# The first batch in sixteen steps by tile, its large loads on ScalarE's queue, and the second batch's first layernorm applied by ScalarE

## The chip, the cores and the metric

The kernel runs on one core of a Trainium2 chip. The metric is the device time of one execution in microseconds. A core has a matrix engine (TensorE, PE in the profile; its weight loads are PEld), VectorE (DVE), ScalarE (ACT), GpSimd (POOL) and SyncE (SP), which here only issues transfers. Sixteen DMA engines move data for all of them. An engine runs its instructions in the order in which they are written and waits on semaphores.

## What is computed

Eight batches of 512 rows of 512 numbers go through a gated cross-attention to 77 context rows and then through a gated feed-forward layer of 1536 hidden units with whole-number weights:

```python
x = x + jnp.tanh(g_xattn[0]) * _L0_xattn_ref(_layernorm(x, axis=-1), ctx_1024, ctx_1024, mask_Bx1xSxS2_ik1, ...)
x = x + jnp.tanh(g_ffn[0]) * _L0_ffn_ref(_layernorm(x, axis=-1), L0_ffn_w_gate, L0_ffn_w_up, L0_ffn_w_down)
```

In the attention, query, key and value are products with 512x512 matrices plus a bias, in 16 heads of 32; scores are masked, go through a softmax, weigh the values, and are projected by `Wo`. The feed-forward part is `silu(gate) * up`, then `down`.

## The kernel before

**Numbers in two halves.** Every float32 operand of a product is scaled by a power of two and split into a float16 high part (mostly by ScalarE) and the float16 rest (VectorE or GpSimd). The power comes from the largest magnitude in the tensor: VectorE reduces along the free axis (`largest`, `largest_weight`), TensorE spreads the result across partitions (`across`), VectorE takes the maximum and the scale (`weight_scales`). For the whole-number matrices `wg`, `wu`, `wd` the low part is needed only if a value is above 2048: VectorE (`low_integers`) and TensorE read a flag and branch on it. With the data at hand the low part is never used.

**Stages.** (1) Start: `x`, the weights and the context are loaded, the first batch is normalised, turned by DMA transposes, and the queries are made; keys of all batches are made from the context and stored to DRAM (`k_all`). (2) The first batch's attention, in 16 slots of `slots(0, False)`, four groups of four heads (`c` = 0 to 3), each of four row tiles (`t`). Between them the engines make the values of all batches and split the feed-forward weights, by the tables `V_STEPS`, `LARGEST_STEPS`, `SCALE_STEPS` and `SPLIT_STEPS`. (3) `project(0)`, the queries of batch 1 (`front(1, 0)`), and the first batch's second layernorm. (4) A loop over batches 1 to 6 in which the attention of batch b runs between the feed-forward products of batch b-1, and a tail for batch 7 and the last feed-forward.

**One tile of the first batch** passes: scores (TensorE L1271), mask and row maximum for two tiles at once (`mask_max`, VectorE L960 and L967), exponentials of four heads with sums (`exps`, ScalarE L670), reciprocal of the sums (`invert_sums`), division (`normalise`, GpSimd L551), the high part (`high_probs`, ScalarE L680), the low part (`low_probs`, VectorE L976), a DMA transpose issued by SyncE (L411), and, when four tiles are there, the product with the values (`weigh_values`, L1289), split again by `high_attn` and `low_attn`. `project` needs all four groups.

**Queues.** SyncE issues the small loads, the transposes, the stores of the values and the 3 MB load of `wd`. ScalarE's queue carries the 3 MB loads of `wg` and `wu`, issued as its first instructions.

Of the kernel before, what the change touches and what calls it, by code (L numbers as in the profile page):

```python
# [20 lines left out]
ALU = mybir.AluOpType  # L21
# [6 lines left out]
P = 128  # L28
# [46 lines left out]
WK, CX, QB, KB, WQ, WV, WG, WU, WD, WO, VB = range(11)  # L75
HI_ORDER = [WQ, WG, WU, WO, WD]
SCALE_ORDER = [WQ, QB, KB, VB, WG, WU, WO, WD]


GROUPS = [(WK, WQ + 1), (WV, WV + 1), (WG, WG + 1), (WU, WU + 1), (WO, WO + 1), (WD, WD + 1)]  # L80
GROUP_OF = {WQ: 0, WV: 1, WG: 2, WU: 3, WO: 4, WD: 5}
READY = [5, 6, 7, 8, 9, 10]
# [3 lines left out]
V_STEPS = {s: s for s in range(B)}  # L86
LARGEST_STEPS = {0: [(WU, 0)], 1: [(WU, 1)], 2: [(WU, 2)], 3: [(WU, 3)], 4: [(WO, 0)],
                 5: [(WD, 0)], 6: [(WD, 1)], 7: [(WD, 2)], 8: [(WD, 3)]}
SCALE_STEPS = {4: [WU], 5: [WO], 9: [WD]}
SPLIT_STEPS = {0: [(WG, 2)], 1: [(WG, 3)], 4: [(WU, 0)], 5: [(WU, 1), (WU, 2)], 6: [(WU, 3)], 7: [(WO, 0)],  # L90
               9: [(WD, 0)], 10: [(WD, 1)], 11: [(WD, 2)], 12: [(WD, 3)]}
CLEAR_STEPS = {0: [(0, 0)], 1: [(0, 1)], 3: [(1, 0)], 5: [(1, 1)], 8: [(2, 0)], 10: [(2, 1)]}
LOW_STEPS = {2: [WG], 7: [WU], 8: [WO]}
# [3 lines left out]
def attention_block(nc, x, ctx_t, mask, g_xattn, g_ffn, wq, bq, wk, bk, wv, bv, wo, bo,  # L97
# [3 lines left out]
    k_v = k_all.rearrange("p (a c) (b s) -> b p a c s", a=2, b=B)  # L101

    with ExitStack() as ctx:
# [27 lines left out]
        k_parts = wu_lo[:, :, :].rearrange("p k n -> p (k n)")[:, 0:2 * KD * B * CT]  # L131
# [37 lines left out]
        flags = sb("flags", [P, 4], I32)  # L169

# [10 lines left out]
        rstd = sb("rstd", [P, 2, TT], F32)  # L181
        eps_sb = sb("eps_sb", [P, TT], F32)
# [4 lines left out]
        k_blocks = sb("k_blocks", [P, 2, KD, KEYS], F16)  # L187
        v16 = sb("v16", [P, 2, D], F16)
# [28 lines left out]
        k_bank = big[0:3] + [aux]  # L217
# [35 lines left out]
        flags_done = sem("flags_done")  # L253
        stats_done = [sem("stats1_done"), sem("stats2_done")]
        mv_done = [sem("mv1_done"), sem("mv2_done")]
        vare_done = [sem("vare1_done"), sem("vare2_done")]
        rstd_done = [sem("rstd1_done"), sem("rstd2_done")]
        xn_done = [sem("xn1_done"), sem("xn2_done")]
# [53 lines left out]
        def across_bank(g):  # L312


            if g < 2:
                return sc[:, :, :].rearrange("p t (n s) -> p (t n) s", s=P)
            return big[2][:, :].rearrange("p (n s) -> p n s", s=P)
# [32 lines left out]
        def _(sp):  # L350
# [7 lines left out]
            def load_keys(b):  # L358
                sp.wait_ge(scores_done, 2 * KD * b)
                for a in (0, 1):  # L360
                    for j in range(HPC):
                        part = slice(HD * j, HD * (j + 1))
                        sp.dma_start(k_blocks[part, a, :, CT * j:CT * (j + 1)],
                                     k_v[b, part, a]).then_inc(k_loaded, 16)
# [5 lines left out]
            def store_values(b):  # L370
                sp.wait_ge(v_lo_done, b + 1)
                for src, first, count, row in ((v_hi, 0, CT, 0), (v_hi, 0, SPLIT, CT),
                                               (v_hi, SPLIT, CT - SPLIT, P), (v_lo, 0, CT, P + CT - SPLIT)):
                    sp.dma_start(v_rows[b, row:row + count, :],
                                 src[first:first + count, b % 2, :]).then_inc(v_stored[b % 2], 16)

            def load_values(b):
                if isinstance(b, int) and b == 0:
                    sp.wait_ge(v_stored[0], 16 * 4)
# [17 lines left out]
            def turn_probs(b, c, r):  # L397
# [10 lines left out]
                for t in (2 * r, 2 * r + 1):  # L408
                    sp.wait_ge(p_lo_done, TT * n + t + 1)
                    sp.sem_inc(turn_due, 1)  # L410
                    sp.dma_start_transpose(turned_probs(b, c)[:, :, P * t:P * (t + 1)],  # L411
                                           p16[:, t, :, :].rearrange("p h s -> p (h s)")).then_inc(p_turned[t], 16)
# [10 lines left out]
            def first_slots():  # L423
# [1052 lines left out]
```

## Time and profile before

| | us |
|---|---|
| median of 3 runs (lowest, highest) | 874.21 (872.72, 874.52) |
| the profiled execution | 874.6 |
| its span, first to last instruction | 872.8 |
| first scores begin | 55.15 |
| `project(0)` begins | 148.11 |
| first feed-forward product begins | 177.37 |
| one pass of the loop (second pass) | 90.90 |

| engine | busy us | share of the span |
|---|---|---|
| PE | 788.5 | 90% |
| DVE | 586.2 | 67% |
| ACT | 503.2 | 58% |
| POOL | 325.8 | 37% |

The share of TensorE is an average. From about 177 us on it hardly stops; before that it often waits. The chain of waits follows the execution back from its last instruction, and a window gives the busy time of each engine in a stretch.

### The profile page before, as it was taken

How to read it: one execution, taken by the hardware profiler on the slowest of the kernel's cores; microseconds unless marked ns; L12 is line 12 of the kernel's file. 1: busy time of each engine (PE TensorE's matmuls, PEld its weight loads, DVE VectorE, ACT ScalarE, POOL GpSimd, SP SyncE). 2: the span in 40 equal slices, each digit the busy share in tenths (PEclk: the TensorE clock that was granted, in tenths of full speed). 3: DMA queues.
4: the chain of work that ended last, by engine and by line, in shares of the span. 5: the costliest groups of instructions: out<-in, count | busy, mean ns of one | idle time of the engine just before them, and what ended most of it. 6: DMA issues, size and time to landing. Idle time of an engine off the chain costs nothing.

```text
span 872.8 us, 14509 instructions
## 1 busy us (share of the span) xinstructions
PE 788.5 (90%) x4244; PEld 350.7 (40%) x4244; DVE 586.2 (67%) x1176; ACT 503.2 (58%) x1537; POOL 325.8 (37%) x361
## 2 busy tenths in 40 slices
PE   6586713889999999999999999999999999999998
PEld 4232200334444444444444444444444444434443
DVE  5676684747776876777676777686877587855431
ACT  1366665359617981699159933994389528951330
POOL 2015453224542453254425442443435342452230
PEclk9798855989999999999999999999999999999999
DMA  9844655505563447334742565336524653552001
GB/s 347 263 163 117 170 133 104 138 4 96 100 157 107 84 86 181 108 60 90 175 133 48 96 149 133 79 72 147 132 83 77 130 139 89 97 110 73 12 1 49
DMA packets 237591, 98.90 MB, mean 113 GB/s; under 512 B 214536, under 2 KB 220280, under 8 KB 237432
## 3 DMA queue, kind: packets, MB, share of 16 engines
q1 hardware_dynamic: 234776, 89.09, 43.7%
q10 hardware_dynamic: 2784, 9.44, 3.0%
q8 instruction: 15, 0.25, 0.1%
q14 instruction: 16, 0.13, 0.0%
HBM read 36.46 MB, written 11.54 MB: 55 GB/s over the span
## 4 chain that ended last, share of the span: by engine, by line
PE 77%; ACT 7%; DVE 6%; SPq 3%; DMA 3%; issue 3%; POOL 1%; DVEq 0%; ACTq 0%; POOLq 0%
PE big L1180 54%; PE big L1362 19%; ACT prob L670 3%; PE sc L1271 3%; PE aux L1289 2%; SPq L411 1%; DMA pt<-in_wq 1%; SPq L394 1%; DVE p L976 1%; ACT p L680 1%; DVE amax_q L1014 1%; DVE xa L910 1%; DVE prob L960 1%; ACT wg_hi L636 1%; ACT stage_b L696 0%
## 5 line engine op out<-in xcount | busy, mean ns | idle before, releaser
L563 POOL TENSOR_TENSOR stage_a<-stage_b,stage_a 128x512 f16<-128x512 f32 x96 | 111.2, 1158 | 295.1 <-ACT stage_a L703 295.1
L1180 PE MATMUL big<-xt,wg_hi 128*128 128x512 f16 x768 | 183.7, 382 | 5.9 <-issue 5.9
L1180 PE MATMUL big<-xt,wu_hi 128*128 128x512 f16 x768 | 182.6, 381 | 0.0
L670 ACT ACTIVATE prob<-prob,nmax 128x77 f32<-128x77 f32 x512 | 176.3, 350 | 8.0 <-DVE nmax L967 8.0
L1362 PE MATMUL big<-wd_hi,stage_a 128*128 128x512 f16 x768 | 169.8, 379 | 0.2 <-POOL stage_a L563 0.2
L988 DVE SCALAR_TENSOR_TENSOR stage_b<-stage_b,big 128x512 f32<-128x512 f32 x96 | 65.7, 685 | 104.0 <-ACT stage_b L696 104.0
L1180 PEld LDWEIGHTS big<-xt,wu_hi 128*128 128x128 f16 x768 | 74.3, 98 | 94.3 <-issue 7.8
L1362 PEld LDWEIGHTS big<-wd_hi,stage_a 128*128 128x128 f16 x768 | 73.7, 98 | 93.9 <-issue 5.5
L1180 PEld LDWEIGHTS big<-xt,wg_hi 128*128 128x128 f16 x768 | 70.9, 98 | 91.6 <-issue 7.8
L680 ACT ACTIVATE p<-prob 128x616 f16<-128x616 f32 x128 | 90.6, 714 | 16.6 <-POOL prob L551 13.5
L551 POOL TENSOR_TENSOR prob<-prob,rsums 128x308 f32<-128x308 f32 x128 | 94.1, 754 | 14.9 <-DVE rsums L972 14.9
L652 ACT ACTIVATE xn<-xa 128x512 f16<-128x512 f32 x60 | 35.1, 623 | 110.7 <-DVE xa L915 106.5
L670 ACT ACTIVATION_READ_ACCUMULATOR prob<-prob,nmax 128x1 f32 x512 | 98.1, 192 | 0.0
L1180 PE MATMUL big<-xt,wq_hi 128*128 128x512 f16 x256 | 77.5, 385 | 10.7 <-DMA xt<-xn 10.7
L703 ACT ACTIVATE stage_a<-stage_b 128x512 f16<-128x512 f32 x96 | 60.0, 625 | 41.7 <-DVE stage_b L997 41.7
L696 ACT ACTIVATE stage_b<-big,tanh_scale 128x512 f32<-128x512 f32 x96 | 64.8, 675 | 26.0 <-PE big L1180 26.0
L997 DVE SCALAR_TENSOR_TENSOR stage_b<-stage_b,big 128x512 f32<-128x512 f32 x96 | 65.9, 686 | 11.5 <-PE big L1180 5.1
L976 DVE SCALAR_TENSOR_TENSOR p<-prob,p 128x308 f16<-128x308 f32 x128 | 63.2, 501 | 7.5 <-ACT p L680 7.5
L574 POOL TENSOR_TENSOR x<-x,stage_b 128x512 f32<-128x512 f32 x28 | 41.0, 1469 | 69.8 <-DMA x<-in_x 69.7
L960 DVE SCALAR_TENSOR_TENSOR prob<-sc,score_scale,cap 128x308 f32<-128x308 f32 x128 | 62.5, 529 | 0.0
L690 ACT ACTIVATE qa_hi<-aux 128x512 f16<-128x512 f32 x32 | 18.8, 588 | 65.9 <-PE aux L1289 65.9
L921 DVE SCALAR_TENSOR_TENSOR xn<-xa,xn 128x512 f16<-128x512 f32 x60 | 54.7, 943 | 0.7
(125 smaller groups left out, 958.7 us busy)
## 6 DMA issues: line engine op xcount, KB each, us to landing
xa<-in_x SPq DMA_DIRECT2D x9, 1024.0 KB, 5.4
out<-x SPq DMA_DIRECT2D x28, 256.0 KB, 2.1
stage_a<-in_wg_t ACTq DMA_DIRECT2D x1, 3072.0 KB, 13.4
stage_b<-in_wu_t ACTq DMA_DIRECT2D x1, 3072.0 KB, 24.3
stage_a<-in_wd_t SPq DMA_DIRECT2D x1, 3072.0 KB, 12.8
x<-in_x SPq DMA_DIRECT2D x12, 256.0 KB, 2.8
x<-in_x ACTq DMA_DIRECT2D x12, 256.0 KB, 2.7
wd_lo<-in_ctx_t SPq DMA_DIRECT2D x2, 616.0 KB, 7.1
```

What stands on the lines that cost most here:

```text
L551: pool.tensor_tensor(p3, p3, rsums[:, c % 2, t, :].unsqueeze(2).to_broadcast((P, HPC, CT)), ALU.mult).then_inc(prob_done, 1)
L563: pool.tensor_tensor(h_lo[:, m, :], hf[:, m % 2, :], h_hi[:, m, :], ALU.subtract).then_inc(h_lo_done, 1)
L670: ins = act.activation(cols, cols, ACT.Exp, bias=nmax[:, c % 2, t, j:j + 1], accum_out=psums[:, c % 2, t, j:j + 1])
L680: act.activation(high, p3.unsqueeze(2).to_broadcast((P, HPC, 2, CT)), ACT.Identity, scale=P_TOP).then_inc(p_hi_done, 1)
L696: act.activation(th[:, m % 2, :], gate_bank[m][:, :], ACT.Tanh, scale=tanh_scale[:, 0:1]).then_inc(tanh_done, 1)
L703: act.activation(h_hi[:, m, :], hf[:, m % 2, :], ACT.Identity).then_inc(h_hi_done, 1)
L960: ins = dve.scalar_tensor_tensor(prob[:, c % 2, t, :].rearrange("p (h s) -> p h s", h=HPC), score_tile(t), score_scale[:, 0:1], cap_f[:, t ...
L976: dve.scalar_tensor_tensor(p16[:, t, :, CT:2 * CT], prob[:, c % 2, t, :].rearrange("p (h s) -> p h s", h=HPC), P_TOP, p16[:, t, :, 0:CT], ...
L988: dve.scalar_tensor_tensor(gt[:, m % 2, :], th[:, m % 2, :], 1.0, gate_bank[m][:, :], ALU.add, ALU.mult).then_inc(gt_done, 1)
L997: dve.scalar_tensor_tensor(hf[:, m % 2, :], gt[:, m % 2, :], h_unscale, up_bank[m][:, :], ALU.mult, ALU.mult).then_inc(hf_done, 1)
L1180: mm = pe.matmul(bank, lhs, rhs, start=(n == 0), stop=(n == len(pairs) - 1))
L1362: mm = pe.matmul(bank[:, :], lhs, rhs, start=(m == 0 and n == 0), stop=(m == MH - 1 and n == len(pairs) - 1))
```

## The change

The first batch is written in other code on all five engines; the loop over batches 1 to 6 and the tail run the same instructions, except that `h_unscale` is now a number in memory and that the per-batch keys come in 4 transfers instead of 8.

- **Start.** SyncE loads `x` and `wq` first, then biases, `wk`, the context and the mask, and `wv` only after the four transposes of the first layernorm. ScalarE issues the load of `wg` after it has split `wq`, and that of `wu` after the queries. Only the first half of the keys (batches 0 to 3) is made before the queries; the second half follows. The largest magnitudes come in other groups (`GROUPS`), so that the scale of `wq` waits for `wq` and its bias alone.
- **First batch.** `slots(0, False)` is replaced by `first_batch`, 16 steps of one tile each with the work on a tile spread over steps n to n+3, and five more steps to finish. The largest magnitudes of `wg` move from the queries into it.
- **Scales of whole numbers.** `wg`, `wu` and `wd` are split by a fixed scale, so ScalarE no longer waits for their largest magnitude. `low_integers` waits for the cleared low parts only on the branch that is not taken here.
- **Large loads.** `wd`, `k_all` and the reload of batch 0 go from SyncE's queue to ScalarE's (`wd` in step 5).
- **Layernorm of batch 1.** VectorE no longer applies it: GpSimd makes a shift (`layernorm_shift1`), and ScalarE applies scale and shift in steps 14 and 15. Two of the four parts of `wd` are split after the last group's `high_attn`.
- **TensorE's branch** comes before the last `weigh_values` and `project(0)` of the first batch instead of after the queries of batch 1.

On TensorE, at the end of the first batch, before (`sc` are the first scores of batch 1, behind its queries, `flags` the number that is branched on, `big<-xt,wg_hi` the first feed-forward product):

```order
L1271 MATMUL sc<-k_blocks,qa_hi 128x2x77 x4
L1271 MATMUL sc<-k_blocks,qa_lo 128x2x77 x2
L1426 TENSOR_LOAD flags
L1426 ISA x2
L1427 COMPARE_AND_BRANCH
L1404 UNCONDITIONAL_BRANCH
L1404 ISA
L1180 MATMUL big<-xt,wg_hi 128x512 x2
```

and after (`aux<-pt,v` is `weigh_values`, of groups 2 and 3, `big<-wo_hi` is `project`):

```order
L1360 MATMUL big<-ident,amax 128x128
L1426 MATMUL aux<-pt,v 32x512 x8
L1581 TENSOR_LOAD flags
L1581 ISA x2
L1582 COMPARE_AND_BRANCH
L1426 MATMUL aux<-pt,v 32x512 x8
L1318 MATMUL big<-wo_hi,qa_hi 128x512
```

The branch has moved from the gap between queries and feed-forward to the gap between the third and the fourth `weigh_values`.

On ScalarE, its first instructions before (`xn<-xa` is the high part of the layernorm, `wg_lo<-big` copies keys to a stage):

```order
L774 DMA stage_a<-in_wg_t 128x4x1536
L774 DMA stage_b<-in_wu_t 128x4x1536
L709 ACT_TABLE_LOAD
L709 ACTIVATE wg_lo<-big,bk_sb 128x308 x3
L709 ACTIVATE wg_lo<-aux,bk_sb 128x308
L652 ACTIVATE xn<-xa 128x512 x4
L636 ACTIVATE wq_hi<-pt,wscale 128x2048
```

and after:

```order
L676 ACT_TABLE_LOAD
L676 ACTIVATE xn<-xa 128x512 x4
L662 ACTIVATE wq_hi<-pt,wscale 128x2048
L852 DMA stage_a<-in_wg_t 128x4x1536
L733 ACTIVATE wg_lo<-big,bk_sb 128x308 x3
L733 ACTIVATE wg_lo<-aux,bk_sb 128x308
```

The layernorm now stands ahead of the copies of the keys, and the load of `wg` behind the split of `wq`.

On SyncE, its transfers around the first transposes before (`xt<-xn` are the transposes, `wd_hi<-in_wv` the load of `wv`, `cap` the mask, `gates` the two gate numbers):

```order
L496 DMA gates<-in_g_xattn 128x1
L497 DMA gates<-in_g_ffn 128x1
L498 DMA wd_hi<-in_wv 128x4x512
L368 DMA cap<-in_mask 128x308
L394 DMA_TRANSPOSE xt<-xn 128x8x128 x4
```

and after:

```order
L381 DMA cap<-in_mask 128x308
L507 DMA bv_sb<-in_bv 128x512
L508 DMA gates<-in_g_xattn 128x1
L509 DMA gates<-in_g_ffn 128x1
L406 DMA_TRANSPOSE xt<-xn 128x8x128 x4
L511 DMA wd_hi<-in_wv 128x4x512
```

The load of `wv` moved behind the four transposes.

The diff, cut to its core:

```diff
-GROUPS = [(WK, WQ + 1), (WV, WV + 1), (WG, WG + 1), (WU, WU + 1), (WO, WO + 1), (WD, WD + 1)]
+GROUPS = [(WQ, QB + 1), (WK, KB + 1), (WV, WV + 1), (WG, WG + 1), (WU, WU + 1), (WO, WO + 1), (WD, WD + 1)]
...
+FIRST_STEPS = KD * TT
+ALL_STEPS = FIRST_STEPS + 5
+WEIGH_STEP = [4 * c + 7 for c in range(KD)]
+V_STEP = [0, 1, 3, 4, 6, 8, 9, 11]
...
+BRANCH_STEP = WEIGH_STEP[KD - 1]
...
+            def first_batch():
+                for n in range(3, FIRST_STEPS + 3):
+                    c, t = (n - 3) // TT, (n - 3) % TT
...
+                    turn_tile(0, c, t)
+                    if n == 3:
+                        store_values(0)
+                        store_values(1)
                         load_values(0)
...
+                    elif n - 2 in V_STEP:
+                        store_values(V_STEP.index(n - 2))
...
+            def layernorm_shift1():
+                pool.wait_ge(rstd_done[0], 2)
+                pool.tensor_tensor(shift[:, :], mv[:, 0, :, 0], rstd[:, 0, :], ALU.mult).then_inc(shift_done, 1)
+                pool.wait_ge(shift_done, 1)
+                pool.tensor_scalar(shift[:, :], shift[:, :], -1.0, None, ALU.mult).then_inc(shift_done, 1)
...
+            def first_batch():
+                for n in range(ALL_STEPS):
+                    if 1 <= n <= FIRST_STEPS:
+                        normalise(0, (n - 1) // TT, (n - 1) % TT)
+                    if n - 1 in V_STEP:
+                        low_values(V_STEP.index(n - 1))
...
+                ins = act.activation(hi[:, :, :].rearrange("p k n -> p (k n)")[:, cols], src[:, cols], ACT.Identity,
+                                     scale=W_TOP / EXACT)
...
+            def first_batch():
+                for n in range(ALL_STEPS):
+                    if n < FIRST_STEPS:
+                        exps(0, n // TT, n % TT)
+                    if 2 <= n < FIRST_STEPS + 2:
+                        high_probs(0, (n - 2) // TT, (n - 2) % TT)
+                    if n - 1 in WEIGH_STEP:
+                        high_attn(0, WEIGH_STEP.index(n - 1))
+                    if n - 1 in V_STEP:
+                        high_values(V_STEP.index(n - 1))
...
+                    for w, quarter in SPLIT_STEPS.get(n, []):
+                        split_in_parts(w, quarter)
+                    if n == 5:
+                        act.wait_ge(w_hi_done, 2)
+                        act.wait_ge(w_lo_done, 2)
+                        act.dma_start(stage_a[:, :].rearrange("p (m n) -> p m n", m=MH),
+                                      wd_t.rearrange("(m p) n -> p m n", p=P)).then_inc(wd_loaded, 16)
+                    if n in (14, 15):
+
+                        act.wait_ge(shift_done, 2)
+                        for t in (2 * (n - 14), 2 * (n - 14) + 1):
+                            act.activation(xa[:, t, :], xa[:, t, :], ACT.Identity, bias=shift[:, t:t + 1],
+                                           scale=rstd[:, 0, t:t + 1]).then_inc(xn_done[0], 1)
...
+                    if n == 16:
+                        act.wait_ge(w_hi_done, 4)
+                        act.wait_ge(w_lo_done, 4)
+                        act.dma_start(x1[:, :, :], x_v[0]).then_inc(first_res_loaded, 16)
+                split_in_parts(WD, 2)
+                split_in_parts(WD, 3)
...
+            def first_batch():
+                for n in range(ALL_STEPS):
+                    if 1 <= n <= FIRST_STEPS:
+                        invert_sums(0, (n - 1) // TT, (n - 1) % TT)
+                    if 3 <= n < FIRST_STEPS + 3:
+                        low_probs(0, (n - 3) // TT, (n - 3) % TT)
+                    if n == 0:
+                        mask_max(0, 0, 1)
+                    elif n < TT * (KD - 1) and n % TT >= 2:
+                        mask_max(0, n // TT + 1, n % TT - 2)
+                    if n - 1 in WEIGH_STEP:
+                        low_attn(0, WEIGH_STEP.index(n - 1))
+                    if n - 1 in V_STEP:
+                        copy_values(V_STEP.index(n - 1))
...
+                    for w, quarter in LARGEST_STEPS.get(n, []):
+                        largest_weight(w, quarter)
...
+                    if n == 15:
+                        integer_scales(WD)
+                        output_scales()
...
+            def first_batch():
+                for n in range(BRANCH_STEP):
+                    if n in ACROSS_STEPS:
+                        across(GROUP_OF[ACROSS_STEPS[n]])
+                    if n in WEIGH_STEP:
+                        weigh_values(0, WEIGH_STEP.index(n))
+                    if n < TT * (KD - 1) and n % TT in (1, 2):
+                        scores(0, n // TT + 1, n % TT - 1)
...
             def overlapped(lo_parts):
+                weigh_values(0, KD - 1)
+                project(0)
+                front(1, 0)
+                pe.wait_ge(w_lo_done, len(HI_ORDER))
+                pe.wait_ge(lo_cleared, 6)
                 with pe.Fori(1, B - 1) as b:
```

## Rows read from the trace of the kernel before

**Rows 1.** Busy time by stretch (count), then granted clock, DMA share, GB/s.

```profile
55.15:148.11 92.96, 43.98 (x200) 15.74 (x200) 61.69 (x129) 59.48 (x171) 43.41 (x36) 0.71 0.52 128
148.11:171.44 23.33, 23.32 (x108) 10.16 (x108) 15.81 (x39) 8.42 (x14) 5.51 (x9) 0.92 0.49 104
177.37:270.74 93.37, 93.24 (x513) 40.89 (x514) 63.89 (x131) 57.50 (x187) 37.53 (x42) 0.97 0.46 97
270.74:361.64 90.90, 90.62 (x513) 40.16 (x514) 65.89 (x135) 58.47 (x189) 37.46 (x42) 1.00 0.49 110
```

**Rows 2.** Timeline of the start: begin, duration, instruction, idle before, releaser.

```profile
12.49 2.46 DVE L898 BATCH_NORM_STATS2 stats<-xa 128x6 f32<-128x512 f32 x4
16.57 2.29 DVE L805 TENSOR_REDUCE amax<-pt 128x1 f32<-128x2048 f32 x1 [1.20 <-DMA pt<-in_wq]
20.33 0.83 DVE L823 TENSOR_REDUCE gmax<-sc 128x5 f32<-128x640 f32 x1 [1.47 <-PE sc L1219]
23.66 2.49 DVE L921 SCALAR_TENSOR_TENSOR xn<-xa,xn 128x512 f16<-128x512 f32 x4
24.51 1.99 ACT L636 ACTIVATE wq_hi<-pt,wscale 128x2048 f16<-128x2048 f32 x1
34.60 2.29 DVE L805 TENSOR_REDUCE amax<-wd_hi 128x1 f32<-128x2048 f32 x1 [3.87 <-DMA wd_hi<-in_wv]
36.81 2.78 DVE L871 SCALAR_TENSOR_TENSOR wu_lo<-wg_lo,wscale,wu_lo 128x2464 f16<-128x2464 f32 x1
55.15 0.31 PE L1271 MATMUL sc<-k_blocks,qa_hi 64*128 64x154 f16 x4 [3.42 <-DVE gmax L823]
```

**Rows 3.** DMA issues in bytes and time to landing (the last number, us).

```profile
wu_lo<-in_wk SPq DMA_DIRECT2D x1, 1024.0 KB, 5.4
wd_hi<-in_wv SPq DMA_DIRECT2D x1, 1024.0 KB, 26.1
stage_a<-in_wd_t SPq DMA_DIRECT2D x1, 3072.0 KB, 12.8
```

**Rows 4.** Timeline of SyncE's queue: begin, duration on the queue, transfer, count.

```profile
24.46 12.94 SPq L394 DMA_TRANSPOSE xt<-xn  x4
39.67 6.28 SPq L506 DMA_DIRECT2D k_blocks<-wu_lo  x8
77.46 2.64 SPq L411 DMA_TRANSPOSE pt<-p  x2
82.91 11.54 SPq L411 DMA_TRANSPOSE pt<-p  x2
168.01 0.38 SPq L382 DMA_DIRECT2D v<-v_rows  x1
```

**Rows 5.** Groups from 55.15 to 148.11: count, busy us, mean ns, idle.

```profile
L680 ACT ACTIVATE p<-prob 128x616 f16<-128x616 f32 x16 | 11.1, 705 | 0.0
L636 ACT ACTIVATE wg_hi<-stage_a,wscale 128x1536 f16<-128x1536 int32 x4 | 6.2, 1564 | 4.7 <-DVE wscale L818 4.7
L960 DVE SCALAR_TENSOR_TENSOR prob<-sc,score_scale,cap 128x308 f32<-128x308 f32 x16 | 7.8, 526 | 0.0
L967 DVE TENSOR_REDUCE nmax<-prob 128x8 f32<-128x616 f32 x8 | 6.4, 795 | 0.3
L1014 DVE TENSOR_REDUCE amax_q<-stage_a 128x1 f32<-128x1536 int32 x4 | 7.0, 1741 | 0.0
```

**Rows 6.** Chain of waits: begin, duration, what (one tile's exponentials; the last transpose).

```profile
60.81 1.37 ACT prob L670 x8
142.30 3.10 DMA pt<-p
```

**Rows 7.** Timeline around the first feed-forward product: VectorE's flag, TensorE.

```profile
167.45 0.15 DVE L1059 TENSOR_SCALAR flags<-big_w 128x1 int32<-128x1 f32 x1
177.37 3.57 PE L1180 MATMUL big<-xt,wg_hi 128*128 128x512 f16 x8 [5.93 <-issue]
184.07 1.90 PE L1180 MATMUL big<-xt,wg_hi 128*128 128x512 f16 x8
```

More of the change, by code:

```diff
@@ L758, in slots @@
                             high_probs(b, c, 3)
-                    if not swiglu:
-                        if s in V_STEPS:
-                            high_values(V_STEPS[s])
-                        for n, quarter in SPLIT_STEPS.get(s, []):
-                            if n == WD and quarter == 0:
-                                act.wait_ge(v_done, B)
-                            split_in_parts(n, quarter)
                 high_layernorm(1, b)
@@ L1365, in down, with slots @@
                     mm.then_inc(down_done, 1)
-            def slots(b, swiglu, lo_parts=False):
+            def first_batch():
[6 more added lines that the diff above has]
+                        scores(0, n // TT + 1, n % TT - 1)
+                    if n in V_STEP[1:]:
+                        for half in (0, 1):
+                            values(V_STEP.index(n), half)
+                    if n == 0:
+                        keys(2, 1)
+                        keys(3, 1)
+            def slots(b, lo_parts):
                 half = MH // 2
@@ L1395, in slots @@
                             scores(b, c, 1)
-                    if not swiglu:
-                        for n, quarter in LARGEST_STEPS.get(s, []):
-                            if n == WO or quarter == 3:
-                                across(GROUP_OF[n])
                 if not isinstance(b, int) or b < B - 1:
@@ L1414, in _ @@
             pe.wait_ge(ident_set, 2)
+            across(GROUP_OF[WQ])
             pe.wait_ge(wk_loaded, 16)
-            for half in (0, 1):
-                for c in range(KD):
-                    keys(c, half)
-                if half == 0:
-                    across(GROUP_OF[WQ])
-            front(0)
-            slots(0, False)
-            front(1, 0)
-            pe.wait_ge(w_lo_done, len(HI_ORDER))
+            for c in range(KD):
+                keys(c, 0)
+            query_chunk(0, 0)
+            across(GROUP_OF[KB])
+            query_chunk(0, 1)
+            query_chunk(0, 2)
+            across(GROUP_OF[WV])
+            query_chunk(0, 3)
+            keys(0, 1)
+            keys(1, 1)
+            scores(0, 0, 0)
+            values(0, 0)
+            scores(0, 0, 1)
+            values(0, 1)
+            first_batch()
             pe.wait_ge(flag_done, 1)
```

485 lines of the change are left out of this document (269 added, 216 removed).

## The prediction

> **What bounds the kernel now.** I read the busy time by stretch first. From the loop on, TensorE is busy for 90.62 of a pass of 90.90 us [rows 1]; that part is its work, and the change leaves it alone. Ahead of the first feed-forward product at 177.37 [rows 7] the kernel is bound by chains between engines. The first batch's attention lasts 92.96 us, in which VectorE works 61.69 and ScalarE 59.48, neither of them full [rows 1]. So a change to the beginning is worth what it brings forward the first feed-forward product, plus what it changes in the pass after it. The beginning has three parts: the start up to the first scores at 55.15 [rows 2]; the attention up to `project(0)`, 92.96; and `project`, queries and a gap up to 177.37. In the last part TensorE is busy for all of 23.33 us [rows 1] and then stands for 5.93 us with no releaser shown [rows 7]. The flag on which it branches was written at 167.45 [rows 7], ten microseconds before. I take those 5.93 us for the branch itself.
>
> **The start.** The first statistics begin at 12.49 [rows 2], when `x` has come in behind `wk` and the context. `x` is now the first transfer, of the size of `wk`, which was first before and landed 5.4 us after its issue [rows 3], near 6.2. From the first statistics to the first low part VectorE took 23.66 - 12.49 = 11.17 us, of which it waited 1.20 for `wq` and 1.47 for the spread of five maxima [rows 2]. The new order puts the normalisation where it waited for the spread, and `wq` is now second. That leaves 8.5, so the first low part is at 14.7 and the first transpose is issued at 15.3, before at 24.46 [rows 4].
>
> The four transposes took SyncE 12.94 us [rows 4], while `wv` on the same queue and `wu` on ScalarE's were coming in: `wv` landed 26.1 us after its issue [rows 3]. Two transposes in a quiet stretch took 2.64 [rows 4]. Issued at 15.3, they end between 15.3 + 5.3 = 20.6 and 28.2, and land some 3 us later [rows 6]. The first two run free; `wg` is issued behind the split of `wq` (1.99 [rows 2], from 14.6), near 17, and meets the others. I take 27, between the ends. Then four queries and their copies, and beside them the chain of the keys: `wv` now follows the transposes and shares with `wg`. `wg`'s size takes 12.8 us [rows 3], `wv` adds a third, and some of it is through by the time the last transpose is: I have `wv` there near 31. Its maximum is 2.29 [rows 2], the scales of the keys some 1.5, two low parts of queries 1.4, the low half of the keys 1.4 (half of 2.78 [rows 2]), four small transfers 3.1 (half of 6.28 [rows 4]) and their landing 2: 42.7. The queries end at about the same time. I put the first scores at 43.5, **11.6 us earlier**. The ends are 42.5 with free transposes, and 48 if the last lands at 31 and the queries (12.3 us) and two key products follow.
>
> On the rule that speaks against the queue's move: the rows do not separate the queues, since `wd` stood ahead of its two slow transposes on their own queue (11.54 us against 2.64 [rows 4]). The Trainium skill, DMA: Bandwidth & Descriptors, "Issuing engines are not separate DMA queues", says that transfers from all engines run on the same DMA engines and interleave, and that spreading them saves only time on the sequencer. By it the transposes beside `wg` and `wd` stay slow; that is the second rival.
>
> **The sixteen steps.** One step of ScalarE is a tile's exponentials (1.37 [rows 6]) and a high part (0.6 back to back, 0.71 alone [rows 5]): 2.0. Added to that are eleven splits of 1.5 (1.56 each [rows 5]), the split of `wo` (1.9), eight values (0.55), key copies, two `high_attn`, and the layernorm of batch 1: four new operations, bounded by the same size's other copies, 0.5 to 0.8, I take 0.55, and four high parts. By steps of four: 13.2, 16.4, 12.9, 16.2, sum 58.7. VectorE has 0.65 a step for reciprocal and low part, six masks of 1.85 (two of 0.53 and one of 0.80 [rows 5]), eleven quarter maxima of 1.7 (1.74 [rows 5]), eight value copies of 0.7, and the remaining weight work: 14.5, 17.7, 18.2, 15.9, sum 66.3. GpSimd has some 35 and is not the bound; its shift for the layernorm (two operations on 128x4) stands behind the reciprocal root and costs 0.5 to 2, with no one waiting before step 14.
>
> I walk through the steps from the first scores, an instruction starting when its engine and its input are there. VectorE needs 1.9 for the first mask, then its 66.3. It waits 1.5 in the first four steps (TensorE makes two key products and a value product ahead of the second scores), and 5.2 in step 8, where `low_attn(0)` stands behind ScalarE's `high_attn(0)` and that behind the fourth transpose, which `wd` holds up. It waits 2.1 in steps 12 to 15. That is 77 at the end of step 15. The tail is 3 for the last two low parts, 2.1 for transposes queued one behind the other, 3.1 to land, 2.7 for the last `weigh_values` and its split: 87.9. The reload of batch 0 (1 MB, 5.4 alone like `wk` [rows 3]) is issued in step 16 beside the last two transposes: nothing to 5.4 in the way, I take 2. With the scores' 0.6: 90.5 against 92.96, **2.4 us less**. The ends: 78 if the waits vanish (1.9 + 66.3 and a tail of 9), and 97 with the wait of step 8 met once more by the stores of the values, which now stand behind the same transposes on SyncE, while `high_values` waits for them on ScalarE with the exponentials queued behind it.
>
> The wait that `low_integers` loses and the fixed scales take nothing off VectorE's sum; they are in it as shorter waits. What hides the layernorm on ScalarE is that VectorE is the fuller engine by 7.6 us. If it were not, the 2.2 us and the wait for the shift would show in full.
>
> **The branch.** It is now taken between the third and fourth `weigh_values`, 7.5 us apart by the walk, with the flag set in step 15 just when the third is done. The 5.93 us end about 1.5 us before the fourth can start, so they are gone from the path; if the flag is late or the gap shorter, up to 5.93 show ahead of `project`. What remains at the old place is the entry of the loop. SyncE passes the same entry at 168.01 within 0.4 us of its last transpose [rows 4]; I count nothing, at most 0.4. What is late next are the transposes of the second layernorm, which land near 170.5 (the issues end at 167.6), 0.9 us before the queries end at 171.44 [rows 1]. So **5.9 us less**.
>
> **The clock.** After the stop the first eight feed-forward products took 3.57 us, later ones 1.90 [rows 7]; the granted clock was 0.97 over that pass against 1.00 in the next [rows 1], so part of it ran at the lower of the two levels (1.2 instead of 2.4 GHz). Without the stop the first pass should last as the second: 93.37 - 90.90, **2.5 us less**.
>
> **Sum.** 11.6 + 2.4 + 5.9 + 2.5 = 22.4. The profiled execution took 874.6 (span 872.8 and 1.8 around it), so 852.2; the median before is 0.4 lower, so 851.8. I say **852**.
>
> **Rivals.**
> - *The fuller engine alone* (0.17): the waits in the walk are mine and vanish; the attention takes 78. For: 9 of my 90 us are waits. Against: VectorE was full for only 61.69 of 92.96 before. 852 - 12.5 = 839.5, with half of it 846.
> - *Shared DMA engines, or the branch in sight* (0.22): the transposes crawl beside `wg` and `wd`. The first scores come at 48 (+4.5) and the steps take 97 (+6.5): 863. Or the gap is too short and 5.9 stay: 858. For: 12.94 and 11.54 us [rows 4] are what crawling looks like. Against: it holds four or five transposes of 24.
> - *ScalarE and VectorE take turns* (0.07, slower): in every step `high_values`, `low_attn` and the exponentials wait for the other engine's same step, so the loads add instead of lying side by side. Price: 66.3 + 58.7 + 11 of ends = 136 instead of 90, so 898. It decides the sign from 24.5 us more than I reckon, when about 42% of ScalarE's 58.7 us fall after VectorE's work instead of beside it. Against: scores are two steps ahead of the exponentials.
> - *No change* (0.02): the same with 22 us lost in turns instead of 46, so 874.
>
> **How the numbers follow.** My own case, 846 to 858, has 0.52. With 0.17 below and 0.22 above, 840 to 867 holds about 0.8: below it is the far end of the first rival, above it the turns. The upper end is 863 with 4 of the branch's 5.9. A measurement here tells about 0.2% from no change; chances are faster 0.91, within 0.2% 0.02, slower 0.07.
>
> **What would show it.** The first scores begin near 43.5 and `project(0)` near 134; the first feed-forward product follows 23.3 us later without a gap and its first eight products take 1.9 us; the pass after it lasts 90.9. VectorE is busy for two thirds to three quarters of the first batch and waits longest for the first group's `high_attn`. The forecast is wrong if the first scores come after 50, if the stop of nearly 6 us is found again anywhere on TensorE's path, or if the sixteen steps take over 100 us.

## The result, and the profile after

| | before | after |
|---|---|---|
| median of 7 runs each, us | 874.89 (872.72 to 876.16) | 869.55 (867.90 to 871.66) |
| profiled execution and its span, us | 874.6, 872.8 | 867.9, 866.1 |
| first scores at, us | 55.15 | 56.43 |
| first scores to `project(0)` | 92.96 | 90.04 |
| `project(0)` to the first feed-forward product | 29.26 | 24.01 |
| from there to the end | 695.43 | 695.62 |

The ratio is 0.9939 (95% interval 0.9926 to 0.9953): the kernel is 5.3 us faster where 22 were forecast, and 869.55 lies above the range. The four stages moved by +1.3, -2.9, -5.3 and +0.2 us in the profiled execution, sum -6.7 like the spans; the forecast had -11.6, -2.4, -5.9 and -2.5. Two of the four arrived in that execution, which is the fastest of its seven. In a second one (e13, below) the stage from the first scores to `project(0)`, called the sixteen steps from here on, took 92.97 us and not 90.04, so the 2.9 is not a sure gain. The busy time by stretch answers to [rows 1] (same columns):

```profile
56.43:146.47 90.04, 46.96 (x216) 18.73 (x217) 64.70 (x133) 61.28 (x179) 44.93 (x38) 0.78 0.65 166
146.47:170.48 24.01, 24.01 (x109) 10.37 (x109) 12.84 (x28) 9.01 (x13) 5.52 (x9) 0.89 0.38 63
170.48:261.88 91.40, 90.75 (x514) 40.19 (x512) 64.81 (x135) 58.51 (x189) 38.52 (x42) 1.00 0.53 110
261.88:353.16 91.28, 90.69 (x516) 40.13 (x513) 66.73 (x135) 58.52 (x189) 37.38 (x42) 1.00 0.49 109
```

TensorE is never idle between `project(0)` and the first feed-forward product, so the stop of 5.93 us [rows 7] is gone. The first pass is 2 us shorter, but the second is 0.4 us longer than in [rows 1].

The timeline of the start, against [rows 2] and [rows 4]:

```profile
6.31 2.47 DVE L999 BATCH_NORM_STATS2 stats<-xa 128x6 f32<-128x512 f32 x4 [6.31 <-DMA xa<-in_x]
14.73 2.48 DVE L1022 SCALAR_TENSOR_TENSOR xn<-xa,xn 128x512 f16<-128x512 f32 x4
14.85 2.00 ACT L662 ACTIVATE wq_hi<-pt,wscale 128x2048 f16<-128x2048 f32 x1 [0.28 <-DVE wscale L895]
14.86 0.46 ACTq L852 DMA_DIRECT2D stage_a<-in_wg_t  x1
15.52 13.64 SPq L406 DMA_TRANSPOSE xt<-xn  x4
31.40 1.01 PE L1318 MATMUL big<-xt,wq_hi 128*128 128x512 f16 x2 [6.41 <-DMA xt<-xn]
35.19 2.29 DVE L882 TENSOR_REDUCE amax<-wd_hi 128x1 f32<-128x2048 f32 x1 [8.49 <-DMA wd_hi<-in_wv]
43.90 2.72 SPq L516 DMA_DIRECT2D k_blocks<-wu_hi  x4
45.03 0.78 ACT L686 ACTIVATE pt<-big,bqs,q_scale 128x512 f32<-128x512 f32 x1 [1.37 <-PE big L1318]
45.03 0.40 ACTq L864 DMA_DIRECT2D stage_b<-in_wu_t  x1
45.70 0.77 ACT L686 ACTIVATE qa_hi<-big,bqs,q_scale 128x512 f16<-128x512 f32 x1
56.43 0.44 PE L1408 MATMUL sc<-k_blocks,qa_hi 64*128 64x154 f16 x4 [7.29 <-DMA k_blocks<-wu_hi]
```

Up to the first transpose at 15.52 everything comes when forecast. Then two loads of ScalarE's queue come in. `wg`'s is issued at 14.86, at the start of the split that stands ahead of it in the program and not behind it, and it lands 12.5 us later. The first two transposes, issued at 15.52 and 17.56, meet it and land 12.5 and 11.5 us after their issue. The other two have to wait behind them: the last is issued at 27.92, when `wg` has landed, and lands in 3.1. That makes the 13.64 us on the queue. `wu`'s is issued at 45.03, at the start of the last query's copies, in the middle of the four small key transfers. The chain of waits of that stretch names both:

```profile
27.92 3.13 DMA xt<-xn
...
46.01 10.28 DMA k_blocks<-wu_hi
```

The last key transfer takes 10.28 us to land its 38.5 KB, where the forecast had 2. Before the change the two loads were on ScalarE's queue too, issued at 9.99 and 10.48, and slowed the transposes as much (12.94 us [rows 4]). But they had landed by 34.8 us, ahead of the key transfers, which then came in quickly. DMA issues before:

```profile
k_blocks<-wu_lo SPq DMA_DIRECT2D x8, 19.2 KB, 1.9
```

So the transposes are not rid of the loads, and the keys have met one for the first time. (`wu_hi` in the transfer's name is the memory that holds the keys before they move; the load goes to `stage_b`.)

### The profile page after: what moved, and what is told of

Read it like the earlier page. It is cut to its first block, busy times and chain, and to the rows that moved or that the text cites. A ratio compares the mean times of both kernels' runs of the same rounds, so it can differ in the third digit from the quotient of the medians.

```text
span 866.1 us, 14425 instructions
## 1 busy us (share of the span) xinstructions
PE 787.1 (91%) x4244; PEld 351.0 (41%) x4244; DVE 584.7 (68%) x1174; ACT 504.8 (58%) x1542; POOL 328.1 (38%) x363
## 4 chain that ended last, share of the span: by engine, by line
PE 53%; ACT 20%; DVE 10%; issue 6%; DMA 6%; SPq 2%; POOL 1%; DVEq 1%; ACTq 1%; POOLq 0%
PE big L1318 31%; PE big L1500 19%; ACT prob L694 11%; ACT stage_b L720 3%; DMA stage_b<-p 2%; DVE stage_b L1089 2%; ACT p L704 2%; DVE stage_b L1098 2%; PE aux L1426 1%; SPq L406 1%; DVE prob L1061 1%; DMA k_blocks<-wu_hi 1%; ACT stage_a L727 1%; PE big L1346 1%; DMA pt<-in_wq 1%
## 5 line engine op out<-in xcount | busy, mean ns | idle before, releaser
L1089 DVE SCALAR_TENSOR_TENSOR stage_b<-stage_b,big 128x512 f32<-128x512 f32 x96 | 65.7, 684 | 94.1 <-ACT stage_b L720 91.5
L1098 DVE SCALAR_TENSOR_TENSOR stage_b<-stage_b,h_unscale,big 128x512 f32<-128x512 f32 x96 | 71.5, 745 | 10.7 <-PE big L1318 3.9
L1077 DVE SCALAR_TENSOR_TENSOR p<-prob,p 128x308 f16<-128x308 f32 x128 | 61.2, 484 | 2.0 <-ACT p L704 2.0
L1068 DVE TENSOR_REDUCE nmax<-prob 128x8 f32<-128x616 f32 x64 | 50.9, 795 | 2.2
## 6 DMA issues: line engine op xcount, KB each, us to landing
stage_a<-in_wg_t ACTq DMA_DIRECT2D x1, 3072.0 KB, 12.5
```

Of the source, the lines that this page charges most:

```text
L1077: dve.scalar_tensor_tensor(p16[:, t, :, CT:2 * CT], prob[:, c % 2, t, :].rearrange("p (h s) -> p h s", h=HPC), P_TOP, p16[:, t, :, 0:CT], ...
L1089: dve.scalar_tensor_tensor(gt[:, m % 2, :], th[:, m % 2, :], 1.0, gate_bank[m][:, :], ALU.add, ALU.mult).then_inc(gt_done, 1)
L1098: dve.scalar_tensor_tensor(hf[:, m % 2, :], gt[:, m % 2, :], h_unscale[:, 0:1], up_bank[m][:, :], ALU.mult, ALU.mult).then_inc(hf_done, 1)
```

## Experiments

Each changes the kernel after, unless it says otherwise; edits shift its line numbers by a few. Times are medians of 4 to 10 runs; ratios are to runs of the kernel before on the same chip. The **collision theory** is that big loads of the other queue stretch small transfers. Where an expectation says "loop" for a length near 90 us, it means the sixteen steps.

**Hold `wu` back (e1).**

```diff
-            act.dma_start(stage_b[...], wu_t[...]).then_inc(wu_loaded, 16)
             split_in_parts(WG, 0)
             copy_keys(0, 1)
+            act.wait_ge(k_first, 16 * HPC)
+            act.dma_start(stage_b[...], wu_t[...]).then_inc(wu_loaded, 16)
             first_batch()
```

> The changed kernel with wu's 3 MB load issued only after the four key transfers have landed. Collision theory (the load, issued at 45.03 us in their midst, makes them crawl): they land 2 to 3 us after their last issue at about 46.6, first scores at 48 to 49.5 instead of 56.43, loop still about 90, time 8 us below the changed kernel, 860 to 863. Rival 1, the transfers are slow by their own shape (four of 154-byte pieces in place of eight): they still land near 56, time unchanged, 869. Rival 2, wu is needed early: scores at 48 but the loop grows by the 11 us of wu's load from step 4 on, time 866 to 870.

861.38 us, ratio 0.9840 (0.9817 to 0.9863): 8.2 below the kernel after. The first scores come at 48.25 with no wait, and the key transfers land 2.2 us (median) after issue. DMA issues of the start, the kernel after first:

```profile
k_blocks<-wu_hi SPq DMA_DIRECT2D x4, 38.5 KB, 5.9
xt<-xn SPq DMA_TRANSPOSE x4, 8.1
```

```profile
k_blocks<-wu_hi SPq DMA_DIRECT2D x4, 38.5 KB, 2.2
xt<-xn SPq DMA_TRANSPOSE x4, 8.4
```

Only the transfers that `wu` no longer meets became quick. Their own shape is not the cause, and the sixteen steps did not wait for the later `wu`: 90.78 us, against 90.04 and 92.97 in two executions of the kernel after.

**Hold `wg` back (e2), and both (e3).**

```diff
             for c in range(KD):
                 copy_keys(c, 0)
+            for t in range(TT):
+                act.wait_ge(x_turned[0][t], 16)
+            act.dma_start(stage_a[...], wg_t[...]).then_inc(wg_loaded, 16)
```

(and the same load taken out of its place behind `wq`'s split)

> The changed kernel with wg's load issued after the four transposes of x have landed, wu's as it was. Collision theory: the transposes, 15.52 to 29.2 beside wg, end at about 22 to 23; first query product at 24 to 25 instead of 31.40; wv issued near 22, its largest value near 28 to 30 instead of 35.19; the keys' low half near 38; wu's load follows the query copies and still meets the key transfers, so first scores at 49 to 51; time 5.5 to 7 us below the changed kernel, 862 to 864. Rival, the transposes are slow by themselves: they end at 28 to 29 again, wv and everything after it does not move, wg is later, time 869 or more.

> Both edits together. Collision theory: first scores at 41 to 43.5 (the time that the prediction gave), the loop about 90 us if wg, wu, wo and wd still come in time for it, time 13 to 15 us below the changed kernel, 854 to 857. Rival 2 (the loads become late for the loop, wu's 3 MB landing 11 us after about 42 and step 4's look for its largest value at about 42+21): no stop if wu lands by 55, otherwise the loop grows and the time stays above 860.

e2: 863.09 us, ratio 0.9860 (0.9825 to 0.9895); e3: 850.76 us, ratio 0.9729 (0.9700 to 0.9758). Timeline of e2:

```profile
15.61 5.49 SPq L406 DMA_TRANSPOSE xt<-xn  x4
25.00 0.59 PE L1320 MATMUL big<-xt,wq_hi 128*128 128x512 f16 x2
35.33 2.72 SPq L516 DMA_DIRECT2D k_blocks<-wu_hi  x4
48.08 0.44 PE L1410 MATMUL sc<-k_blocks,qa_hi 64*128 64x154 f16 x4 [7.52 <-DMA k_blocks<-wu_hi]
```

and of e3:

```profile
15.42 5.50 SPq L406 DMA_TRANSPOSE xt<-xn  x4
34.26 2.71 SPq L516 DMA_DIRECT2D k_blocks<-wu_hi  x4
39.43 0.31 PE L1411 MATMUL sc<-k_blocks,qa_hi 64*128 64x154 f16 x4
```

Without `wg` beside them the transposes take 5.5 us instead of 13.6. In e2 `wu` still meets the key transfers, and they again cost their 7.5 us of wait. Each load costs about 8 us of start, and together 17.0 (56.43 - 39.43): they add, since they hit transfers that follow each other in one chain. e3 comes close to the forecast's 852, but in part by luck: its start is 4 us better than forecast (39.43 against 43.5), and the clock's 2.5 us are missing (847.9 - 152.23 = 695.67 from the first feed-forward product on, against 695.43 before).

**One queue, no wait (e7).** `wg` behind `wv`, and `wu` behind the key transfers, both on SyncE's queue:

```diff
             sp.dma_start(wv_sb, wv[...]).then_inc(wv_loaded, 16)
+            sp.dma_start(stage_a[...], wg_t[...]).then_inc(wg_loaded, 16)
...
+            sp.dma_start(stage_b[...], wu_t[...]).then_inc(wu_loaded, 16)
             sp.dma_start(x1[...], wo[...]).then_inc(wo_loaded, 16)
```

> The changed kernel with wg's and wu's loads on SyncE's queue in the order of the program and with no wait added: wg behind wv, wu behind the four key transfers. Theory (transfers of one queue go in order, those of two queues share the DMA engines): the four transposes take 5.5 us, wv lands by 27, the key transfers are issued near 34.5, land behind the rest of wg, 37 to 40, and are not met by wu; first scores 39.5 to 41.5, time 850 to 853, as with both loads held back on ScalarE's queue. Rival (all transfers interleave whatever their queue): wu, issued right behind the key transfers, stretches them to about 10 us again, first scores 46 to 48, time 858 to 862.

852.31 us, ratio 0.9747 (0.9716 to 0.9778), first scores at 39.69. `wu` is issued the moment the last key transfer has been, and does not touch it:

```profile
34.52 2.71 SPq L518 DMA_DIRECT2D k_blocks<-wu_hi  x4
37.28 0.60 SPq L519 DMA_DIRECT2D stage_b<-in_wu_t  x1
39.69 0.31 PE L1408 MATMUL sc<-k_blocks,qa_hi 64*128 64x154 f16 x4
```

So a large load that stands behind the small transfers on their own queue needs no wait. e7 alone does not say whether that is due to the queue or to the later issue: a load issued at the same time on ScalarE's queue was not run. The packets say that the queue matters. In the kernel after, from 22 to 24.5 us, `wg` (q10 is ScalarE's queue) and the second transpose (q1, SyncE's) are on their way. Packets, MB and share of the DMA engines:

```profile
q10 hardware_dynamic: 153, 0.94, 98.2%
q1 hardware_dynamic: 153, 0.04, 6.9%
```

The two queues take turns packet by packet, and a packet of `wg` is over twenty times as large, so the transpose crawls. In e7 `wg` is issued 0.63 us behind `wv` on one queue. All packets there from 23 to 25.5 us, and then from 26.5 to 32:

```profile
q1 hardware_dynamic: 425, 0.87, 98.4%
q1 hardware_dynamic: 380, 2.33, 102.4%
```

First come packets of some 2 KB, those of `wv`, and only then those of some 6 KB, `wg`'s. `wv` lands in 5.7 us, against 5.4 and 5.6 in e2 and e3, where `wg` was held back. This is what the Trainium skill, DMA: Bandwidth & Descriptors, "Queues, rings and completion order", states: a DMA engine alternates between queues packet by packet, and takes descriptors of one ring in order. The trace agrees, with 153 packets of each queue in 2.5 us, and with `wv` ahead of `wg` in e7. The rule of the Trainium skill that I weighed in the prediction (DMA: Bandwidth & Descriptors, "Issuing engines are not separate DMA queues") holds as far as it says that transfers of different engines interleave. That those of one queue did not is what e7 makes use of.

**The longer passes (e4).** The change reads the hidden layer's scale from memory, one number for each partition, where before it was a constant.

```diff
-                dve.scalar_tensor_tensor(hf[:, m % 2, :], gt[:, m % 2, :], h_unscale[:, 0:1], up_bank[m][:, :],
+                dve.scalar_tensor_tensor(hf[:, m % 2, :], gt[:, m % 2, :],
+                                         0.5 * H_TOP * (DEQUANT / (W_TOP * XN_SCALE)) ** 2 * (EXACT / 64.0) ** 2, up_bank[m][:, :],
```

> The changed kernel with the hidden layer's scale as a number written in the instruction (1024 times the one of the kernel before, valid for these weights) instead of read from memory for each partition, as it was before the change. Theory: L1098 falls from 0.73 to 0.68 us, the probabilities' chain is 0.2 us earlier at each last weigh, TensorE's wait of about 0.4 us per pass for the transposed probabilities goes, passes 90.9 instead of 91.28, time 2.0 to 2.8 us below the changed kernel, 866.8. Rival: the passes are longer because of the four key transfers or of the order at the pass's end; then passes stay 91.28, time 869.5.

867.69 us, ratio 0.9912 (0.9889 to 0.9936): 1.9 below the kernel after, with sixteen steps that lasted 93.06 us in the profiled execution. The passes are those of before. Groups on VectorE of the kernel after:

```profile
L1098 DVE SCALAR_TENSOR_TENSOR stage_b<-stage_b,h_unscale,big 128x512 f32<-128x512 f32 x96 | 71.5, 745 | 10.7 <-PE big L1318 3.9
```

The same group, and busy time by stretch, of e4:

```profile
L1098 DVE SCALAR_TENSOR_TENSOR stage_b<-stage_b,big 128x512 f32<-128x512 f32 x96 | 65.8, 686 | 10.3 <-PE big L1319 3.8
```

```profile
172.83:263.99 91.16, 90.61 (x514) 40.20 (x512) 64.14 (x135) 58.38 (x189) 38.55 (x42) 1.00 0.53 111
263.99:354.89 90.90, 90.61 (x516) 40.26 (x513) 66.02 (x135) 58.45 (x189) 37.33 (x42) 1.00 0.50 109
```

The operand from memory takes 59 ns more. VectorE is not the bound there (66 of 91 us busy), yet TensorE waited for the turned probabilities (`stage_b<-p`) for 0.8 us in the first two passes, in both of them, and in e4 for 0.4, in the first only. From the first feed-forward product on, e4 needs 865.9 - 172.83 = 693.07, against 695.62: 2.5 us, as much as the clock's gain that had disappeared.

**The branch at its old place (e5, e12).** e5 is the kernel after, e12 is e3, each with these lines moved ahead of the branch; e13 is the kernel after, unchanged, for the spread between executions.

```diff
             first_batch()
+            weigh_values(0, KD - 1)
+            project(0)
+            front(1, 0)
+            pe.wait_ge(w_lo_done, len(HI_ORDER))
+            pe.wait_ge(lo_cleared, 6)
             pe.wait_ge(flag_done, 1)
```

> The changed kernel with TensorE's branch taken where it stood before the change: after the first project and the queries of batch 1. Theory (the stop of 5.93 us is the branch itself, and it lowers the granted clock of what follows): a stop of 5.5 to 6.5 us ahead of the first feed-forward product, its first eight products at about 3.6 instead of 1.90, a first pass of 93.5 to 94 instead of 91.40; time 7.5 to 8.5 us above the changed kernel, 877 to 878. Rival 1, the stop came from the old beginning (the transposes landing late, or a weight's low half): no stop at the old place, time 869 to 870. Rival 2, the clock falls for another reason: the stop returns but the first pass stays 91.4, time 875.5.

> The version with both loads held back (850.76 us; third to fourth weigh 14.2 us, stop 0), with TensorE's branch at its old place, after the queries of batch 1. Theory 1 (hiding the branch saves its stop and the clock and costs nothing): a stop of 5.5 and a first pass longer by 2.5, loop unchanged at 89.3, time 8.0 longer, 858.5 to 859.5. Theory 2 (the branch taken between the third and the fourth weigh makes the transposes of those steps land 2 us later, as the first trial of the branch in sight had 11.6 us there against 13.7): the same stop and pass, but third to fourth weigh 12 to 12.3, loop 87.2, and time 4 to 6 longer, 855 to 857.

> The changed kernel again, beside the one above, for the spread of its stages between executions: first scores at 56 to 57, third to fourth weigh 13.7 (theory 2) or anywhere from 11.6 to 14.3 (theory 1, the difference was chance), time 868.5 to 870.5.

e5: 874.00 us, ratio 0.9995 (0.9978 to 1.0012), 4.5 above the kernel after, where 7.5 to 8.5 were expected. e12: 858.27, ratio 0.9800 (0.9782 to 0.9817), 7.5 above e3, between its two theories. e13: 869.82, ratio 0.9940 (0.9923 to 0.9956). The stop and the slow pass return in both; e5's timeline and busy time by stretch:

```profile
173.03 3.57 PE L1318 MATMUL big<-xt,wg_hi 128*128 128x512 f16 x8 [5.46 <-issue]
```

```profile
173.03:267.01 93.98, 93.55 (x513) 40.87 (x513) 62.85 (x131) 57.62 (x187) 38.64 (x42) 0.97 0.45 96
```

After the stop eight products take 3.57 us again, and the granted clock of the pass is 0.97. So the stop is the branch, and it costs 5.5 plus some 2.5 in the pass. But part comes back in the sixteen steps. TensorE's timeline at the third and the fourth `weigh_values`, of the kernel after and then of e12:

```profile
130.30 1.04 PE L1426 MATMUL aux<-pt,v 128*32 128x512 f16 x8 [0.69 <-DMA pt<-p]
144.00 1.05 PE L1426 MATMUL aux<-pt,v 128*32 128x512 f16 x8 [12.65 <-DMA pt<-p]
```

```profile
113.79 1.04 PE L1429 MATMUL aux<-pt,v 128*32 128x512 f16 x8 [0.70 <-DMA pt<-p]
125.32 1.04 PE L1429 MATMUL aux<-pt,v 128*32 128x512 f16 x8 [10.48 <-DMA pt<-p]
```

From one to the other 13.7 us with the branch between them (13.7 to 14.3 in the eight profiles that have it there and leave the reload and the buffers as they are), 11.5 in e12 and 11.6 in e5. TensorE waits for transposes in both cases, and these land 2 us later beside the hidden branch. The chain of waits has the issue of the last transposes and the last landing, in the kernel after and then in e12:

```profile
135.76 2.92 SPq L426
138.79 4.97 DMA pt<-p
```

```profile
119.23 2.15 SPq L426
121.49 3.59 DMA pt<-p
```

The sixteen steps shrink with it: 87.18 us in e12 (89.27 in e3) and 88.04 in e5 (90.04 and 92.97). That much is shown; e12 does not gain those 2 us in time, as its start is 1.2 us and its tail 1.9 us longer than e3's, for which I have no cause. The traces also show what moves with the branch. Between the third and the fourth `weigh_values` the queue q8, whose kind the profile calls instruction, moves two packets in all eight of those profiles and none in e5 and e12, where two come around the stop. Kernel after from 130.3 to 144 us:

```profile
q8 instruction: 2, 0.03, 0.9%
```

The Trainium skill, Runtime: NRT & Kernel Launch, "Instruction fetch mechanics", says that a taken branch to a target outside the prefetch window waits for a fetch by DMA. The trace agrees as far as the two packets at the stop of 5.46 us go. That the same two packets hold up the transposes when the branch is hidden fits, but no run here separates it.

**The layernorm of batch 1 back on VectorE (e9).** ScalarE's four operations and GpSimd's shift are out, and `apply_layernorm1(1)` stands at VectorE's step 14.

> The changed kernel with batch 1's first layernorm applied by VectorE again (four operations of 0.57 us at step 14) and without GpSimd's shift (1.73 and 0.23 us) and ScalarE's four operations (0.80 each). If VectorE's own work sets the pace of the steps (my prediction, VectorE fuller by 3 us of 90): loop 1.5 to 2.5 longer, time 871 to 872. If the turns between the engines set it, or the last transposes: 868.5 to 870.5, no difference that can be told. If ScalarE's wait for the shift is on the path: 2 shorter, 867.5.

869.54 us, ratio 0.9944 (0.9924 to 0.9963), against 869.55. VectorE's work in the steps rises from 64.70 to 68.90, ScalarE's falls from 61.28 to 58.69, and nothing comes of it that can be told: the steps take 91.42, between the 90.04 and 92.97 of the two executions with ScalarE's layernorm. VectorE's sum alone does not set the end of the steps. With these intervals a difference of up to 2 us could hide, and the chain of waits of the kernel after does pass through GpSimd's shift (1.74 us at 124.40) and ScalarE's four operations behind it.

**The end of the steps (e8, e10, e11).** In the first batch the four groups' transposed probabilities go to one buffer, `pt16`, one group after the other. e8 is e3 with the constant scale and the reload of batch 0's `x` at step 14; e10 adds a second buffer; e11 is e7 with the constant and the buffer.

```diff
         def turned_probs(b, c):
-            return pt16_too if c % 2 and not (isinstance(b, int) and b == 0) else pt16
+            if isinstance(b, int) and b == 0:
+                return pt16_too if c == 2 else pt16
+            return pt16_too if c % 2 else pt16
...
-                    elif t == 0:
+                    elif t == 0 and c != 2:
-                        sp.wait_ge(pv_done, c)
+                        sp.wait_ge(pv_done, 1 if c == 1 else 2)
```

> Both loads held back, the hidden scale as a number, and besides the 1 MB reload of batch 0's x issued at step 14 instead of step 16, as soon as wo's low half is done (about 107.8 there). Expected of the first three: 850.8 - 2.5 = 848.3. Theory of the reload (in the run with both loads held back it was issued at 113.34 and the last four transposes of the first batch, ready by 117.8, ended at 122.3 and landed near 126.2): it is through by 114 to 115, the transposes end near 119.5 to 120.5, the last weigh starts 2 to 4 us earlier, loop 85.5 to 87.5 instead of 89.27, time 844.5 to 846.5. Rival, the transposes are slow by waiting for one another: loop 89, time 848.3.

> The version with both loads held back, the scale as a number and the early reload (848.20 us, loop 88.44), with a second buffer for the transposed probabilities of the third group in the first batch (the memory of wu's integers, free by then), so that the third and the fourth group's transposes no longer wait for the weigh before theirs. Theory (the last four transposes, ready from 112, were issued at 117.06 only after the third weigh had freed their buffer): they are issued as the low parts come, the last at 119 to 120, the last weigh begins 1.5 to 3 us earlier, loop 85.5 to 87, time 845.5 to 847. Rival, the low parts of the last two tiles, which stand behind VectorE's wait for the third weigh, set the end: loop 88, time 848.

> The version with both loads in order on SyncE's queue (852.31 us), the scale as a number and the second buffer, reload at its old place. Theory: 852.3 - 2.5 for the passes - 1.5 to 3 for the buffer: 847 to 848.5. If the reload at step 16 collides with transposes that are now spread out, the loop gains nothing, 850.

e8: 848.20 us, ratio 0.9691 (0.9664 to 0.9717), the sum of its known parts and nothing from the reload. My theory of it fell: the steps take 88.44 instead of 89.27 us, where 85.5 to 87.5 were expected. The reload, moved, now meets transposes of the third group. The third `weigh_values` starts later after the first scores (75.8 us; 72.6 in e3), the gap to the fourth is shorter (10.2; 14.2), the sum hardly moves. The transposes of a group may also start only when the weigh before it has read the buffer that they write. SyncE's waits for that (total, times, longest), in the kernel after from 30 to 178 us and, of these, from 115 to 146; then in e10 from 30 to 150:

```profile
SPq L425 <- PE aux L1426: 12.1, 3, 7.3
SPq L425 <- PE aux L1426: 3.1, 1, 3.1
```

```profile
SPq L427 <- PE aux L1432: 7.4, 1, 7.4
```

The longest wait is the second group's, and it stays in e10. The second buffer takes away the third group's and the fourth's, 1.7 and 3.1 us.

e10 runs in **846.87 us**, ratio 0.9680 (0.9659 to 0.9702): the fastest here, 22.7 us below the kernel after. Its steps take 86.20 us in the profiled execution, which is the fastest of its five. But its median is only 1.3 us below e8's, and their runs overlap (844.21 to 848.26; 847.46 to 849.73). e11, with the same buffer, runs in 848.62 us, ratio 0.9696 (0.9674 to 0.9718), and its steps take 88.87 against 88.95 in e7: no gain in the steps, where 1.5 to 3 were expected. So what the buffer is worth is not shown. In e11 the late reload may stay in the way of the last transposes, or something else does: that was not separated.

## Why the prediction was wrong, by its own steps

- **The start, "first scores at 43.5, 11.6 us earlier"**, is the step that failed. Its first half was exact: statistics at 6.31 (near 6.2), the low part at 14.73 (14.7), the first transpose at 15.52 (15.3). Two terms in it failed. "The first two run free; `wg` is issued behind the split of `wq`, near 17": it was issued at 14.86, the first two were met and held the others up, and the first query came at 31.40; `wv`, behind them, landed at 35.2 and not 31. "Four small transfers 3.1 and their landing 2": the landing took 10.28, because I placed `wu`'s load nowhere. It stands behind the query copies in ScalarE's program, and I did not ask where that falls among the other queue's transfers. With these two the first scores came at 56.43, past the 50 that I had named as a sign of being wrong. e1 gives the price of the second, 8 us, and e2 of the first, about 8; with both gone the start beats the forecast (39.43).
- **The rival "shared DMA engines"** named the right resource, and its 48 for the first scores is what e1 shows with the transposes met and the keys free (48.25). It missed `wu`, too, and its longer steps did not come.
- **The queues.** I weighed only whether the queue matters, and left open what stands in which order on one. By e7 a small transfer is safe ahead of a large one on the same queue. `wg` and `wu` were on the other queue before and after, and their later issue met other transfers.
- **The sixteen steps, 90.5**: 90.04 in the profiled execution, 92.97 in e13's, against 92.96 before. The length was near, but that 2.4 us were gained is not shown, and the exact hit is luck. Loads were 64.70 for VectorE (66.3) and 61.28 for ScalarE (58.7). VectorE's wait for the first group's `high_attn` was 4.1 us (5.2), but its longest was the last group's, 6.7. And in e9 4.2 us more work on VectorE, the fuller engine, did not show. What TensorE waits for at the end are the last group's transposes: 12.65 us.
- **The layernorm on ScalarE** took 0.80 an operation, not 0.55, and VectorE was fuller by 3.4 us, not 7.6. That it cost nothing is shown by e9 to about 2 us only.
- **The branch, 5.9**: project to feed-forward fell by 5.25, with no gap. The third and the fourth `weigh_values` were 13.7 us apart and not 7.5, so the branch had more room than I reckoned. That hiding it would be free was not so, by the 2 us of later transposes.
- **The clock, 2.5**: half right. The first eight products took 1.90 us and the first pass 91.40. The other passes grew by 0.4 us each, which took the gain back. The step had no term for the added operand of `hidden_part`, an instruction that runs 96 times, in the part I said the change leaves alone.
- **A sum:** the rival with the turns needs 22.4 us more than I reckon to change the sign, by the forecast's own sum, and not 24.5. Nothing else hangs on it.

## What to carry to other kernels

When a large load on a second queue gets a new time, look up which small transfers of the first queue are in flight when its issue falls due, and add them up along the chain; put the load behind them on the same queue, or hold it by their semaphore. An operand that moves from a constant to memory belongs in the sum, also on an engine that is not the bound, if a full engine waits for its last result. Before work is moved from one engine to another, look at what the engine waits for at the end of the stage: here it was transposes.

## What the hardware showed that I had not expected

- ScalarE's queue issues a load while the activations ahead of it in the program still run: `wu` at 45.03, before the copies at 45.03 and 45.70 were done. In e1 and e2 a wait on a semaphore held it.
- 3 MB on another queue turned the landing of 38.5 KB in pieces of 154 bytes from 2.2 into 5.9 us (median; 10.28 for the last), and four transposes from 5.5 into 13.6 us of queue time. The two queues sent 153 packets each in the same 2.5 us, of some 6 KB and of a quarter KB.
- A scalar operand read per partition costs VectorE 59 ns on a 128x512 operation (745 against 686).
- A branch hidden in TensorE's idle time was followed by transposes that landed 2 us later, and two packets of the queue q8 moved with the branch.
